# Attention in a one-chip transformer block: another order of the head loop on VectorE and ScalarE, plain column sums for three heads, later weight splits, other raw slots

## The diff under test

- Raw slots: units 4 and 5 go to the slots of units 2 and 3 (free once those are split), and 6 and 7 to those of 0 and 1 (free once used).
- In the head loop ScalarE's order becomes: key copy, exps of the head before, high copy of head i - 2 (was i - 3), next query, first scaling of head i - 1 (was i - 2), weight split, down split. VectorE's becomes: key low, maxima, normalize, weight low of the iteration before, next query low, reciprocal of head i - 1 (was i - 2), probability low of head i - 2 (was i - 3), down low.
- The last three heads are not normalized: their column sums are plain matmuls of the exps with the reciprocal row sums as weights, and their order against the values changes.
- In the output stage unit 22 + h is split in iteration h + 1 (was h).
- The first down row and the keys are loaded later.

```diff
+    def raw_slot(self, u):
+        return u % self.RAWS if u < self.RAWS else (u + self.WHOLE) % self.RAWS
+
     def load(self, sp, u):
         if u >= self.RAWS:
-            before = u - self.RAWS
+            before = u - self.RAWS if u >= 2 * self.RAWS else (u + self.WHOLE) % self.RAWS
...
+    SPLIT_SUMS = HEADS - 3
...
+        self.RW = sb("t_row_weights", [P, HEADS - self.SPLIT_SUMS, TT, HEADS])
...
+        pool.memset(self.RW[:, :, :, :], 0.0).then_inc(self.set, 1)
...
             act.copy(self.KH[:, i % 2], PS[:, self.K[i % 2], 0:TP]).then_inc(self.kh, 1)
-            if i >= 3:
-                probability_high(i - 3)
+            if i:
+                probability(i - 1)
+            if 2 <= i < self.SPLIT_SUMS + 2:
+                probability_high(i - 2)
+            if i + 1 < HEADS:
+                query(i + 1)
+            if 1 <= i < self.SPLIT_SUMS + 1:
+                scale_first(i - 1)
             for u in self.split_at(i):
                 stream.high(act, u)
-            if i:
-                probability(i - 1)
-            if i + 1 < HEADS:
-                query(i + 1)
-            if i >= 2 and i < HEADS - 1:
-                scale_first(i - 2)
             if i % 2 and i < HEADS - 1:
                 down.high(act, i // 2)
         value(0)
         probability(HEADS - 1)
-        probability_high(HEADS - 3)
         value(1)
-        probability_high(HEADS - 2)
...
-        probability_high(HEADS - 1)
         value(2)
         value(3)
...
-            if HEADS + stream.SLOTS + h < U_UP:
-                stream.high(act, HEADS + stream.SLOTS + h)
+            if h and HEADS + stream.SLOTS + h <= U_UP:
+                stream.high(act, HEADS + stream.SLOTS + h - 1)
...
         def inverse(h):
             dve.wait_ge(self.exps, TT * (h + 1))
-            dve.reciprocal(self.RC[:, h % 3], self.RS[:, h % 3]).then_inc(self.inv, 1)
+            out = self.RC[:, h % 3] if h < self.SPLIT_SUMS else self.RW[:, h - self.SPLIT_SUMS, :, h]
+            dve.reciprocal(out, self.RS[:, h % 3]).then_inc(self.inv, 1)
...
             dve.tensor_tensor(self.KL[:, i % 2], PS[:, self.K[i % 2], 0:TP], self.KH[:, i % 2].bitcast(F32), ALU.subtract).then_inc(self.kl, 1)
-            if i >= 2:
-                inverse(i - 2)
             if i:
                 maximum(i - 1)
-            if i >= 3:
-                probability_low(i - 3)
+            if 2 <= i < self.SPLIT_SUMS + 2:
+                normalize(i - 2)
+            if i:
+                for u in self.split_at(i - 1):
+                    self.stream.low(dve, u)
             if i + 1 < self.stream.WHOLE:
                 self.root_queries(dve, i + 1)
             if i + 1 < HEADS:
                 query_low(i + 1)
-            for u in self.split_at(i):
-                self.stream.low(dve, u)
-            if i == HEADS - 1:
-                scale_first(i - 2)
-                normalize(i - 2)
-                maximum(i)
-            elif i >= 2:
-                normalize(i - 2)
+            if i:
+                inverse(i - 1)
+            if 2 <= i < self.SPLIT_SUMS + 2:
+                probability_low(i - 2)
             if i and i % 2 == 0:
                 down.low(dve, i // 2 - 1)
+        maximum(HEADS - 1)
+        for u in self.split_at(HEADS - 1):
+            self.stream.low(dve, u)
         r = slice(0, HEADS)
...
-        inverse(HEADS - 2)
-        scale_first(HEADS - 2)
-        probability_low(HEADS - 3)
-        normalize(HEADS - 2)
         inverse(HEADS - 1)
-        scale_first(HEADS - 1)
-        normalize(HEADS - 1)
-        probability_low(HEADS - 2)
...
-            if HEADS + self.stream.SLOTS + h < U_UP:
-                self.stream.low(dve, HEADS + self.stream.SLOTS + h)
+            if h and HEADS + self.stream.SLOTS + h <= U_UP:
+                self.stream.low(dve, HEADS + self.stream.SLOTS + h - 1)
...
         def column_sums(h):
+            if h >= self.SPLIT_SUMS:
+                pe.wait_ge(self.inv, h + 1)
+                for t in range(TT):
+                    last = pe.matmul(PS[0:HEADS, self.CP, 0:TP], self.RW[:, h - self.SPLIT_SUMS, t], self.E[:, h % 3, t],
+                                     start=False, stop=h == HEADS - 1 and t == TT - 1)
+                last.then_inc(self.col_done, 1)
+                return
...
         column_sums(HEADS - 4)
-        values(1), values(2)
         column_sums(HEADS - 3)
+        values(1)
+        column_sums(HEADS - 2)
+        values(2)
+        column_sums(HEADS - 1)
         values(3)
-        column_sums(HEADS - 2)
-        column_sums(HEADS - 1)
...
-                    if u == stream.READY:
+                    if u == stream.READY + 1:
                         down.load(sp, 0)
+                    if u == HEADS:
                         experts.sync_keys(sp)
```

More of the change, by code:

```diff
@@ L160, in load @@
                 sp.wait_ge(self.used, before + 1)
-        sp.dma_start(self.RAW[:, u % self.RAWS], self.source[u]).then_inc(self.loaded[u % self.RAWS], 16)
+        sp.dma_start(self.RAW[:, self.raw_slot(u)], self.source[u]).then_inc(self.loaded[self.raw_slot(u)], 16)
     def wait_loaded(self, eng, u):
-        eng.wait_ge(self.loaded[u % self.RAWS], 16 * (u // self.RAWS + 1))
+        eng.wait_ge(self.loaded[self.raw_slot(u)], 16 * (u // self.RAWS + 1))
     def high(self, act, u):
@@ L172, in high @@
             act.wait_ge(self.used, u - slots + 1)
-        act.copy(self.H[self.nth(u)[1]][:, :], self.RAW[:, u % self.RAWS]).then_inc(self.highs, 1)
+        act.copy(self.H[self.nth(u)[1]][:, :], self.RAW[:, self.raw_slot(u)]).then_inc(self.highs, 1)
     def low(self, pool, u):
@@ L177, in low @@
         pool.wait_ge(self.highs, n + 1)
-        pool.tensor_tensor(self.L[slot][:, :], self.RAW[:, u % self.RAWS], self.H[slot][:, :].bitcast(F32), ALU.subtract).then_inc(self.lows, 1)
+        pool.tensor_tensor(self.L[slot][:, :], self.RAW[:, self.raw_slot(u)], self.H[slot][:, :].bitcast(F32), ALU.subtract).then_inc(self.lows, 1)
     def raw(self, u, half, a):
-        return self.RAW[:, u % self.RAWS, half * D + a * P:half * D + (a + 1) * P]
+        return self.RAW[:, self.raw_slot(u), half * D + a * P:half * D + (a + 1) * P]
     def part(self, u, half, a):
@@ L677, in __init__ @@
         (self.set, self.sel, self.rooted, self.q_done, self.qh, self.ql, self.kh, self.kl, self.qm_high, self.qm, self.s_done, self.class_done, self.maxed,
-         self.exps, self.inv, self.scaled_act, self.scaled, self.p_ready, self.p_high, self.p_low, self.col_done, self.class_bias, self.class_exp, self.class_inv, self.sums, self.sums_h, self.sums_l, self.v_done, self.vs,
+         self.exps, self.inv, self.scaled_act, self.p_ready, self.p_high, self.p_low, self.col_done, self.class_bias, self.class_exp, self.class_inv, self.sums, self.sums_h, self.sums_l, self.v_done, self.vs,
          self.b_done, self.vt, self.v_high, self.v_low, self.out_done, self.added) = core.sems("t_",
-            "set sel rooted q_done qh ql kh kl qm_high qm s_done class_done maxed exps inv scaled_act scaled p_ready p_high p_low col_done "
+            "set sel rooted q_done qh ql kh kl qm_high qm s_done class_done maxed exps inv scaled_act p_ready p_high p_low col_done "
             "class_bias class_exp class_inv sums sums_h sums_l v_done vs b_done vt v_high v_low out_done added")
@@ L690, in gpsimd_set @@
         pool.memset(self.E[:, :, :, T:TP], 0.0).then_inc(self.set, 1)
+        pool.memset(self.RW[:, :, :, :], 0.0).then_inc(self.set, 1)
         pool.memset(self.CE[:, T:TP], 0.0).then_inc(self.set, 1)
-        pool.wait_ge(self.set, 7)
+        pool.wait_ge(self.set, 8)
         for h in range(HEADS):
@@ L763, in value_high @@
             act.copy(self.VH[:, h % 2], self.VT[:, h % 2]).then_inc(self.v_high, 1)
-        act.wait_ge(self.set, 8)
+        act.wait_ge(self.set, 9)
         query(0)
@@ L832, in inverse @@
             dve.wait_ge(self.exps, TT * (h + 1))
-            dve.reciprocal(self.RC[:, h % 3], self.RS[:, h % 3]).then_inc(self.inv, 1)
[L835 to L838, removed]
+            out = self.RC[:, h % 3] if h < self.SPLIT_SUMS else self.RW[:, h - self.SPLIT_SUMS, :, h]
+            dve.reciprocal(out, self.RS[:, h % 3]).then_inc(self.inv, 1)
         def normalize(h):
             e = self.E[:, h % 3]
[L842 to L845, removed]
+            dve.wait_ge(self.scaled_act, h + 1)
             dve.scalar_tensor_tensor(e[:, 0], e[:, 1], self.RC[:, h % 3, 1:2], e[:, 0], ALU.mult, ALU.add).then_inc(self.p_ready, 1)
@@ L889, in vector @@
         dve.tensor_reduce(self.CM[r, 1:2], PS[r, self.CS, 0:T], AX.X, ALU.max, negate=True).then_inc(self.class_bias, 1)
-        inverse(HEADS - 2)
-        scale_first(HEADS - 2)
-        probability_low(HEADS - 3)
-        normalize(HEADS - 2)
         inverse(HEADS - 1)
-        scale_first(HEADS - 1)
-        normalize(HEADS - 1)
-        probability_low(HEADS - 2)
         dve.wait_ge(self.class_exp, 1)
```

(7 more changed lines are left out.)

## What the kernel has to compute

```python
h = _L0_tok_ref(x, ...)                                   # token mixer
h = concatenate([cls_tok, h], axis=1)                     # 257 tokens
h = h + _L0_attn_ref(_layernorm(h), w_qkv, w_o)           # 16 heads of 128
h = h + _L0_ffn_ref(_layernorm(h), Wq, keys, e_down, e_up)

def _L0_attn_ref(x, w_qkv, w_o):
    ...
    scores = jnp.einsum('bhqd,bhkd->bhqk', q, k) / jnp.sqrt(jnp.float32(D_HEAD))
    probs = jax.nn.softmax(scores, axis=-1)
    values = jnp.einsum('bhqk,bhkd->bhkd', probs, v)      # no sum over keys: v is scaled by
    values = values.transpose(0, 2, 1, 3).reshape(...)    # the column sums of probs
    out = jnp.einsum('bsf,fh->bsh', values, w_o)
```

## Baseline

| | |
|---|---|
| median of 3 runs | 380.55 us |
| the profiled execution | 381.4 us, span of its slowest core shown 378.8 us |
| busy on that core | PE 287.0, DVE 291.7, ACT 244.3, POOL 12.3 us |
| chain that ended last | PE 43%, ACT 21%, DVE 20%, issue 13% |
| head loop, 90 to 170 us of the span | PE 65.3, DVE 58.6, ACT 56.6 us busy of 80 |
| output stage, 191 to 240 us | PE 43.6, DVE 30.9, ACT 23.9 us busy of 49 |
| granted TensorE clock | 0.83 in 90 to 110 us, 0.91 in 130 to 150 us, 1.00 in the rest of the loop |

### One profiled run, no edit

The page is one execution under the profiler, slowest core; times in us unless marked ns, Lnnn a source line. Parts: engine busy times, 40 slices in busy tenths (PEclk is TensorE's granted clock), DMA queues, the critical chain, the costliest instruction groups (busy, mean ns, idle before and its releaser), DMA issues.

```text
span 378.8 us, 7860 instructions; the slowest of 8 cores (371.8 to 378.8 us)
## 1 busy us (share of the span) xinstructions
PE 287.0 (76%) x2432; PEld 266.8 (70%) x2432; DVE 291.7 (77%) x624; ACT 244.3 (64%) x628; POOL 12.3 (3%) x36
## 2 busy tenths in 40 slices
PE   0122406695978798898679997999879999999975
PEld 0111305585967687797689887999869999998865
DVE  3999899485667877786556566778999988878973
ACT  0899994363677677774454643489848878769610
POOL 0000000400000000000000000000600000000000
PEclk9999999999799989999989999999989999999999
DMA  7100000009544344442145545000022446412301
GB/s 200 61 1 0 0 0 4 3 6 257 185 155 150 122 159 139 141 138 86 56 157 205 184 150 153 17 1 0 3 59 81 141 142 186 139 63 104 119 2 57
DMA packets 13255, 36.25 MB, mean 96 GB/s; under 512 B 1440, under 2 KB 2592, under 8 KB 13216
## 3 DMA queue, kind: packets, MB, share of 16 engines
q1 hardware_dynamic: 13216, 35.76, 29.5%
HBM read 35.23 MB, written 0.53 MB: 94 GB/s over the span
## 4 chain that ended last, share of the span: by engine, by line
PE 43%; ACT 21%; DVE 20%; issue 13%; DMA 1%; DVEq 1%; ACTq 0%
PE psum L94 25%; PE psum L1173 9%; ACT e_v L1253 5%; ACT m_z L483 4%; ACT m_angle L473 3%; PE psum L1192 3%; DVE e_v L1345 2%; ACT w_high L173 2%; DVE t_bias L828 2%; DVE d_low L217 2%; PE psum L525 2%; DVE t_exp L846 1%; DVE e_v L1350 1%; ACT d_high L213 1%; PE psum L555 1%
## 5 line engine op out<-in xcount | busy, mean ns | idle before, releaser
L1253 ACT ACTIVATE e_v<-e_second,e_first 128x128 f32<-128x128 f32 x224 | 68.7, 394 | 0.0
L1345 DVE SCALAR_TENSOR_TENSOR e_v<-e_v,e_tau 128x512 f32<-128x512 f32 x64 | 48.9, 782 | 9.7 <-ACT e_v L1253 8.8
L1173 PE MATMUL psum<-e_w,w_raw 128*128 128x258 f32 x224 | 54.6, 388 | 0.0
L94 PE MATMUL psum<-x_high,w_high 128*128 128x258 f32 x176 | 51.5, 292 | 0.1
L94 PE MATMUL psum<-x_low,w_high 128*128 128x258 f32 x176 | 51.1, 291 | 0.0
L94 PE MATMUL psum<-x_high,w_low 128*128 128x258 f32 x176 | 51.1, 290 | 0.0
L178 DVE TENSOR_TENSOR w_low<-w_raw,w_high 128x1024 fp32r<-128x1024 f32 x34 | 41.5, 1224 | 11.4 <-ACT w_high L173 11.4
L1173 PEld LDWEIGHTS psum<-e_w,w_raw 128*128 128x128 f32 x224 | 41.4, 195 | 5.0
L173 ACT CAST w_high<-w_raw 128x1024 fp32r<-128x1024 f32 x34 | 35.2, 1042 | 8.3 <-DMA w_raw<-weights 7.5
L94 PE MATMUL psum<-x_high,d_high 128*128 128x258 f32 x128 | 39.9, 312 | 0.0
L94 PE MATMUL psum<-x_low,d_high 128*128 128x258 f32 x128 | 36.2, 283 | 0.0
(11 more groups left out here) (239 smaller groups left out, 716.5 us busy)
## 6 DMA issues: line engine op xcount, KB each, us to landing
w_raw<-weights SPq DMA_DIRECT2D x50, 512.0 KB, 4.0
d_raw<-down_rows SPq DMA_DIRECT2D x32, 256.0 KB, 3.9
out<-tokens SPq DMA_DIRECT2D x4, 129.0 KB, 2.7
m_inputs<-mix SPq DMA_DIRECT2D x1, 259.0 KB, 3.3
e_keys<-keys SPq DMA_DIRECT2D x2, 128.0 KB, 4.9
constants<-consts SPq DMA_DIRECT2D x1, 96.5 KB, 3.0
```

Of the source, the lines that this page charges most:

```text
L94: last = pe.matmul(out, w, v, start=start and n == 1, stop=stop and n == 3 * len(terms))
L1173: last = pe.matmul(o, stream.raw(u, part, f), self.WF[:, c % self.WS], start=start, stop=stop)
L1253: made = act.activation(self.V[:, i % self.VS, h, r], self.S2[:, y * KH + h], ACT.Identity, bias=self.S1[:, y * KH + h, rg * self.RG + r:r ...
L1345: dve.scalar_tensor_tensor(a, a, self.TAU[:, y * KH + h:y * KH + h + 1], a, ALU.is_ge, ALU.mult).then_inc(self.kept, 1)
```

## Forecast, written ahead of the run

No engine is full in the head loop; a ring through ScalarE and VectorE sets the pace. The terms +5 - 2.6 - 2.7 - 1.5 gave about -2 us, so 378.7 us, range 373.5 to 383.0.

## Measured

Slower: a run takes 1.2% more time than it did.

The changed kernel takes 384.39 us (median of 4 runs, 383.8 to 386.85) against 380.54 us (4 runs of the kernel before, one more than ahead of the prediction). The ratio is 1.012, 95% interval 1.0065 to 1.0175: it is slower by 1.2%, where the prediction had 378.7 us and at most 383.0.

A forecast was written before the change was run, and what follows sets the result against it.

The forecast's parts named there:

- about 5 us: Head loop: a new ring of 5.5 us a head against 5.05, costing about 5 us over twelve heads.
- a wait for the exps: TensorE in the head loop: the 11.8 us wait for `t_pl` goes and comes back as a wait for the exps.
- The early start: First heads: units 4 and 5 load earlier, the 2.5 us DMA wait goes, second head starts about 2.6 us earlier.
- The end of the loop: Last three heads: no scaling, copy or low part, TensorE waits less, six plain matmuls cost more; about 2.7 us less.
- The output stage: Output stage: each split one head later gives back about 1.5 us of the 8.5 us wait for `t_vl`.
- The rival: Head loop, posed in the follow-ups: TensorE causes the time; period stays 5.5 us, kernel 384 us; no chance given.

## Looking back

### Why the prediction was wrong

**The main cause, and it was foreseen.** The kernel got slower because the new order of the head loop closes a ring through both engines: ScalarE copies the key; VectorE forms its low part, two maxima, the normalized sum, the weight low, the query low and the reciprocal; only then may ScalarE scale, split the next weight and copy the next key. The trace gives 5.27 us for one turn, and 5.79 us with a down split. From the key copy of head 3 to that of head 15 it takes 69.4 us instead of 64.6, on all eight cores. Moving the reciprocal alone to before the weight low brought the stretch to 62.9 us and the kernel to 379.6 us (ratio to the kernel before 0.9939); putting the old order back alone brought it to 65.4 us and the kernel to a ratio of 1.0009 against 1.012. The prediction said "about 5 us" for this stretch, and 4.8 were measured. It also said that the 11.8 us wait for `t_pl`, the low part of the probabilities, would come back as a wait for the exps. It did: on core 1, 10.6 us of the one before, 14.1 us of the other after.

The agreement of the 5 us is in part luck. The prediction took 5.5 us a head against 5.05, which over twelve heads is 5.4 and not 5. The averages were 5.78 and 5.38 us: both were too low by about 0.3 us, since in this stretch two iterations split two weight units (6.74 us, and 6.38 us for the one behind) and 5.05 us was the distance of a single pair of instructions. The two errors cancel in the difference.

The Trainium skill, Perfetto Trace Analysis, section Optimization Strategy, advises to find the gaps of the engine in question, to see what blocks it, and to make that dependency start sooner. The case agrees with a limit: the change removed the gap for `t_pl` on the slowest core (on core 1, 0.6 of 10.6 us is left), and the time rose, since the gap was the visible end of a ring, and the ring that took its place is longer.

**What failed: the terms set against it.** The prediction subtracted 6.8 us from the 5: 2.6 us for an early start, 2.7 us for the end of the loop, 1.5 us for the output stage. They measured about 0.3, 0.7 and 1.1 us, some 2 us in all, so the loss in the loop was left standing.

- *The early start, 2.6 us.* The prediction let the wait of 2.5 us for the first streamed weight unit go and everything behind it start that much earlier. On the core that it read this from, the slowest of before, the step itself came true: from the key copy of head 0 to that of head 1 it took 6.6 us before and 3.7 after. But the longest wait of that kind was anything from 0.45 to 2.6 us on the eight cores, and on the median core this stretch gained 1.4 us. And the new ring sets the pace of heads 1 and 2 too, which the prediction charged only from head 3 on: up to the key copy of head 3 the median core gave 1.5 us back. From head 0 to head 3 the cores of before took 12.6 to 16.6 us, median 14.8; after, 14.5 on all. The gain was 0.3 us on the median core and 1.9 on the slowest. With the raw slots put back the stretch stayed at 14.5 us, so they are worth nothing in the new order. With the old order and the new slots it took 12.5 us.
- *The end of the loop, 2.7 us.* The prediction held that the last three heads, freed of scaling, copy and low part, would save this much in spite of the plain sums. From the key copy of head 15 to the first `t_vl` (the low part of the scaled values, where the output stage begins) it took 14.4 us before and 13.7 after, so 0.7 us. The timeline of TensorE after, on core 1, shows one head's sums (two plain matmuls, four entries) and the next one's:

```profile
170.93 1.05 PE L943 MATMUL psum<-t_exp,t_row_weights 128*16 128x258 f32 x4
173.53 1.04 PE L943 MATMUL psum<-t_exp,t_row_weights 128*16 128x258 f32 x4
```

  The next matmul starts 0.97 us after the first of them, where the two split matmuls of a head took 0.24 us. By an estimate from these two figures three heads cost 2.2 us more, most of what the shorter chain had gained; no run has the plain sums taken out. TensorE sets the pace up to the sums: that part took 10.1 us on the two slow-clocked cores and 9.0 on the other six. Behind them a handover grew: ScalarE copies the last values before it copies the sums, these values now come later, and VectorE waited 1.9 us for the high part of the sums instead of 0.6 (core 1), which is the 1.3 us that the stretch from the sums to the first `t_vl` is longer.
- *The output stage, 1.5 us.* From the first to the last `t_vl` it became 1.1 us shorter, close to the forecast. What was not priced is behind it: the splits release the raw slots later, the last down rows are loaded later, and ScalarE waits 1.8 to 4.1 us for them just before the second norm (at most 0.2 us before). With the splits put back, this wait vanished (at most 0.3 us on a core) and the stage grew by 1.4 us at equal clock; the spans of the cores at a granted clock of 0.90 to 0.92 were then 382.2 us on average, against 381.8 with the later splits (in a kernel that has the old raw slots as well), so the later splits are worth next to nothing in sum.

**The sum, done again with the measured terms** (median cores): -1.4 up to head 1, +1.5 to head 3, +4.8 in the loop, -2.0 and +1.3 at its end, -1.1 in the output stage make +3.1; the median core's span rose by 3.6 and the time by 3.9 us. Two cores, 3 and 7, also took 150.5 and 150.8 us behind the output stage, where the others needed 145.4 to 147.6. They are the two with the long waits for the down rows, 3.9 and 4.1 us. The wait shows in the stretch from the last `t_vl` to the first high copy of the normed tokens: 12.9 and 12.7 us on these two, 10.1 to 10.9 us on the others, whose waits of 1.8 to 2.8 us cost little or nothing, because ScalarE would otherwise have waited for VectorE there. So the long waits account for 2 to 3 of the 4 us, on the cores that end last.

**The rival** was that TensorE had become the limit, by its 19 us more of busy time, the plain sums and the lower clock on two cores. The 19 us go with the clock: on a core at 0.987 TensorE's busy time was 288.5 us against 285.5 before. The loop took 69.4 us on cores at a granted clock of 0.78 and at 1.00 alike, and moving one short VectorE instruction gave 6.5 us back with all matmuls in place. It is excluded as the main cause.

### What to carry to other kernels

Before reordering two engines that hand work to each other, write down every ring (an instruction, what it releases on the other engine, and back to its next instance) and add the start-to-start times; where no engine is full, as here, the longest ring sets the period, whatever wait the profile names. Here a reciprocal of 0.17 us stood behind a weight low of 1.22 us and a query low of 0.43 us, and moving it ahead of them gave 0.5 us a head on average. So put what the other engine waits for ahead of what only later iterations need. Price a loop by the average over its iterations, not by one pair of instructions. Take the size of a gain from all cores, not from the slowest: a wait for a DMA on one core may be absent on the next. And once the main ring is priced as a loss, each term set against it needs the same care, along with what the shifted work pushes out behind it.

### What the runs showed of the hardware

It also depended on the kernel. The version with the early reciprocal, the one with the old loop order and the one with the old output splits had all cores at a mean of about 0.9 in every run compared (64, 64 and 24 core records); the changed kernel had 2 of 32 there (its four runs were made apart from these, and whether on the same chip is not on record), with the old raw slots 10 of 40, and the kernel before, on the same chip as these versions, 50 of 136. A denser loop cannot be all of it, since the version with the old output splits has the slow loop. Why it is granted differently is open. In the kernel before, cores at the lower clock had spans 2.1 us longer on average (378.0 against 375.9 us), and with the old raw slots 2.7 us longer (381.8 against 379.1), so part of a gain on the other engines can be lost to it.
